# Attention heads of a cross-attention block: reciprocals of the row sums spread by GpSimd and a DMA transpose of 16-bit halves, matmuls with the values placed behind the next scores

**Trace summary.** One profiled execution on the slowest core, in us unless ns is written; L12 is line 12 of the kernel. 1 busy time (PEld: TensorE's weight loads), 2 busy tenths in 40 slices (PEclk: granted clock), 3 DMA queues, 4 the chain that ended last, 5 costly groups with the idle time before them and its releaser, 6 DMA issues. The chain is left out here.

```text
span 2008.0 us, 43654 instructions
## 1 busy us (share of the span) xinstructions
PE 1937.3 (96%) x13682; PEld 1069.4 (53%) x13682; DVE 1411.2 (70%) x2467; ACT 1161.9 (58%) x2007; POOL 667.0 (33%) x726
## 2 busy tenths in 40 slices
PE   7999988999999999999999998999999999999999
PEld 5444435666666666666666665444444444444444
DVE  5765638898988989898988986755556464546542
ACT  4333328888888888889888885532323232323321
POOL 1010005666666666666666664000000000000000
PEclk9999999999999999999999999899999999999999
DMA  6786769888887888888877885634435253434110
GB/s 224 201 223 193 219 186 251 192 201 187 204 186 191 198 190 195 190 203 186 201 189 193 194 191 127 218 120 155 136 133 171 98 193 113 144 126 149 66 42 21
DMA packets 528972, 341.49 MB, mean 170 GB/s; under 512 B 415824, under 2 KB 465104, under 8 KB 528848
## 3 DMA queue, kind: packets, MB, share of 16 engines
q1 hardware_dynamic: 510016, 295.45, 57.7%
q0 software_dynamic: 18896, 45.19, 7.2%
HBM read 216.20 MB, written 42.47 MB: 129 GB/s over the span
## 5 line engine op out<-in xcount | busy, mean ns | idle before, releaser
L955 DVE CUSTOM_DVE_ANT_0 biased<-ps_attend,skew 128x1024 f32<-128x1024 f32 x512 | 624.2, 1220 | 101.3 <-PE ps_attend L1067 89.9
L1084 PE MATMUL ps_attend<-ident,probs 128*128 128x128 f32 x3072 | 430.0, 277 | 29.6 <-ACT probs_T L1019 27.6
L1006 ACT ACTIVATE probs<-biased,neg_max 128x1024 f32<-128x1024 f32 x384 | 442.7, 1157 | 14.6 <-DVE neg_max L955 13.2
L1084 PEld LDWEIGHTS ps_attend<-ident,probs 128*128 128x128 f32 x3072 | 351.3, 141 | 154.8 <-ACT probs_T L1019 83.0
L1294 ACT ACTIVATE hidden<-ps_feed,b1T 128x512 f32<-128x512 f32 x128 | 87.9, 687 | 497.7 <-PE ps_feed L1463 497.6
L1463 PE MATMUL ps_feed<-xT,w_cut 128*128 128x512 f16 x1536 | 351.7, 380 | 4.3 <-issue 2.7
L1473 PE MATMUL ps_feed<-w_cut,h_cut 128*128 128x512 f16 x1536 | 349.8, 379 | 0.0
L1067 PE MATMUL ps_attend<-k_parts,q_parts 128*128 128x512 f16 x1024 | 309.6, 384 | 7.4 <-PEq L87 4.4
L882 POOL TENSOR_TENSOR qk_cut<-probs,qk_cut 128x1024 f16<-128x1024 f32 x128 | 275.0, 2148 | 10.6
L1047 PE MATMUL ps_attend<-probs_T,v_head 128*32 128x256 f32 x3072 | 273.4, 385 | 0.0
L1391 DVE CAST h_cut<-hidden 128x512 f16<-128x512 f32 x128 | 54.4, 425 | 281.8 <-ACT hidden L1294 281.8
(11 more groups left out here) (95 smaller groups left out, 1871.5 us busy)
## 6 DMA issues: line engine op xcount, KB each, us to landing
weights_in<-in_w SPq DMA_DIRECT2D x128, 512.0 KB, 4.8
skew<-rel_scratch SPq DMA_DIRECT2D x64, 960.0 KB, 5.6
q_parts<-q_scratch SPq DMA_DIRECT2D x64, 256.0 KB, 3.1
k_parts<-k_scratch SPq DMA_DIRECT2D x128, 128.0 KB, 2.8
c_in<-in_ctx SPq DMA_DIRECT2D x8, 1024.0 KB, 5.9
x_in<-in_x POOLq DMA_DIRECT2D x8, 1024.0 KB, 6.7
k_scratch<-qk_cut SPq DMA_DIRECT2D x32, 256.0 KB, 2.5
v_scratch<-v_out SPq DMA_DIRECT2D x32, 256.0 KB, 2.5
```

The source lines that it names most:

```text
L955: dve.tensor_tensor_reduce(out=biased[:, t % 4], in0=ps[:, 2 * (t % 2):2 * (t % 2) + 2].rearrange("p b k -> p (b k)"), in1=skew[:, p, at:a ...
L1006: act.activation(probs[:, slot_of(unit)], biased[:, unit % 4], ACT.Exp, bias=bias, scale=-1.0, accum_out=row_sum[:, par, tile:tile + 1]).t ...
L1084: ins = pe.transpose(bank[:, k * P:(k + 1) * P], probs[:, slot_of((t - LAG) % QT), kt * P:(kt + 1) * P], ident[:])
```

**Starting point.**

| | whole span | 300 to 1180 us |
|---|---|---|
| length, us | 2008.0 | 880.0 |
| PE busy, us | 1937.3 | 847.45 |
| DVE busy, us | 1411.2 | 787.30 |
| ACT busy, us | 1161.9 | 784.50 |
| POOL busy, us | 667.0 | 575.04 |
| share of the DMA engines | 57.7% + 7.2% by queue | 0.85 |
| granted clock of PE | 0.99 | 1.00 |

**Task.**

```python
def _L0_xattn_ref(q, k, v, mask, w_q, w_k, w_v, w_o, rel_emb):   # B=4, S=1024, H=16, D_K=32
    query = (q @ w_q.T)...; key_ = (k @ w_k.T)...; value = (v @ w_v.T)...   # (B, H, S, D_K)
    scores = jnp.einsum('bhqd,bhkd->bhqk', query, key_) / jnp.sqrt(jnp.float32(D_K))
    scores = scores + rel_bias.transpose(2, 0, 1)[None]      # rel_emb[q - k + S - 1]
    scores = jnp.where(mask, scores, -1000000000.0)
    attn = jax.nn.softmax(scores, axis=-1)
    x = jnp.einsum('bhqk,bhkd->bhqd', attn, value)
    return x.transpose(0, 2, 1, 3).reshape(batch, seq_len, H * D_K) @ w_o.T

x = x + _L0_xattn_ref(_layernorm(x), ctx_1024, ctx_1024, mask, ...)
x = x + _L0_ffn_ref(_layernorm(x), ...)     # 8 experts, 512 tokens each, 512 -> 2048 -> 512, gelu
```

**Patch.** The repeated reciprocals are written as 16-bit halves, turned by one more DMA transpose in each head, and put together in `spread` by GpSimd; TensorE's two transposes and ScalarE's copy fall away. The matmuls with the values move from behind the turning of a step to behind the scores of the step after it, ahead of its turning. VectorE scales the finished output one step later, and the small sum that makes `neg_max_scaled` stands ahead of VectorE's copy out of the bank. On GpSimd the split of the output stays between the splits of the two tiles, now behind the new spreading.

```diff
-        items += [("half", t, 0), ("half", t, 1)]
-        if t == 5:
-            items.append(("spread", t, 0))
+        items += [(t, 0), (t, 1)]
...
-    VALUES_NEXT = {5: (0,), 7: (1, 2, 3)}
-    VALUES_AFTER = {1: (4,), 3: (5, 6, 7)}
+    VALUES_NEXT = {6: (0,)}
+    VALUES_AFTER = {0: (1, 2, 3), 2: (4,), 4: (5, 6, 7)}
...
-        recip_rows = sb("recip_rows", [P, 2, CHUNKS, DK], F32)
+        recip_rows = sb("recip_rows", [P, 2, 2, CHUNKS, DK], U16)
+        recip_rows_T = sb("recip_rows_T", [P, 2, 2, P], U16)
...
+            def turn_reciprocals(n):
+
+                sp.wait_ge(recip_repeated, n * 2)
...
+                sp.dma_start_transpose(out=recip_rows_T[:].rearrange("p a u q -> p (a u) q"),
+                                       in_=recip_rows[:].rearrange("p a u c d -> p (a u c d)")).then_inc(recip_turned, DMA)
+
             def head(i, p):
                 n = i * 2 + p
                 if real(n, 1) and not (isinstance(n, int) and n == NH - 1):
                     scores_side(n + 1, 1 - p)
+                if real(n, 1):
+                    turn_reciprocals(n)
                 turn_probs(n, p, 0)
...
                 pool.wait_ge(recip_done, n)
                 if real(n, 2):
-                    pool.wait_ge(item_ready, count(n, spread_idx - PER))
+                    pool.wait_ge(recip_turned, (n - 1) * DMA)
                 settle(pool, pool_gate)
-                pool.tensor_copy(recip_rows[:], recip[:, 1 - p].rearrange("p (c u) -> p u c", u=2).unsqueeze(3)
-                                 .to_broadcast([P, 2, CHUNKS, DK])).then_inc(recip_repeated, 1)
+                halves = recip[:, 1 - p].bitcast(U16).rearrange("p (c u x) -> p x u c", u=2, x=2)
+                for x in range(2):
+                    pool.tensor_copy(recip_rows[:, x], halves[:, x].unsqueeze(3).to_broadcast([P, 2, CHUNKS, DK])
+                                     ).then_inc(recip_repeated, 1)
+
+            def spread_reciprocals(n, p):
+
+                pool.wait_ge(recip_turned, n * DMA)
+                if real(n, 2):
+                    pool.wait_ge(o_ready, n - 1)
+                settle(pool, pool_gate)
+                halves = spread[:, 1 - p].bitcast(U16).rearrange("p (q x) -> p x q", x=2)
+                for x in range(2):
+                    pool.tensor_copy(halves[:, x], recip_rows_T[:, x].rearrange("p u q -> p (u q)")
+                                     ).then_inc(spread_ready, 1)
...
                     if t == 2 and real(n, 1):
                         repeat_reciprocals(n, p)
+                    if t == 5 and real(n, 1):
+                        spread_reciprocals(n, p)
                     if t in (2, 6) and real(n):
                         cut_probs(n, t // 4)
...
-                    if t == LAG + 1 and real(n, 2):
+                    if t == LAG + 2 and real(n, 2):
 
                         dve.wait_ge(values_ready, n - 1)
-                        dve.wait_ge(read_act, count(n, spread_idx - PER, "act"))
+                        dve.wait_ge(spread_ready, (n - 1) * 2)
...
+                    if t in BY_DMA and real(n):
...
+                        dve.tensor_scalar(neg_max_scaled[:, p, BY_DMA[t]:BY_DMA[t] + 1], neg_max[:, col:col + 1],
+                                          PROBS_LOG_SCALE, None, ALU.add).then_inc(scaled_max, 1)
...
-                            act.copy(spread[:, 1 - p], bank[:, 0:QC]).then_inc(read_act, 1)
...
-                            for u in range(2):
-                                ins = pe.transpose(bank[:, u * P:(u + 1) * P],
-                                                   recip_rows[:, u].rearrange("p c d -> p (c d)"), ident[:])
...
                     if t in VALUES_NEXT and real(n, 1):
                         for kt in VALUES_NEXT[t]:
                             weighted_values(i if p == 1 else i - 1, 1 - p, n, kt)
                     if t in VALUES_AFTER and real(n, 2):
                         for kt in VALUES_AFTER[t]:
                             weighted_values(i - 1, p, n, kt)
+                    for idx in range(first_item[t], PER if t == QT - 1 else first_item[t + 1]):
...
+                            ins = pe.transpose(bank[:, k * P:(k + 1) * P],
+                                               probs[:, slot_of((t - LAG) % QT), kt * P:(kt + 1) * P], ident[:])
+                        ins.then_inc(item_ready, 1)
```

More of the change, by code:

```diff
@@ L34 @@
 U8 = mybir.dt.uint8
+U16 = mybir.dt.uint16
 P = 128
@@ L667, in attend_phase @@
         if (t - LAG) % QT in BY_DMA:
-            items.append(("hole", t, 0))
             continue
-        items += [("half", t, 0), ("half", t, 1)]
-        if t == 5:
-            items.append(("spread", t, 0))
+        items += [(t, 0), (t, 1)]
     PER = len(items)
@@ L676, in attend_phase @@
     ACT_HALVES = {(t, 0) for t in range(QT)} | {(6, 1)}
-    spread_idx = items.index(("spread", 5, 0))
     def item_exists_at(n, idx):
-        return items[idx][0] != "hole" and (not isinstance(n, int) or item_exists(n, idx))
+        return not isinstance(n, int) or item_exists(n, idx)
     def by_act(idx):
-        kind, t, h = items[idx]
-        return kind != "half" or (t, h) in ACT_HALVES
+        return items[idx] in ACT_HALVES
     def item_exists(n, idx):
-        kind, t, _ = items[idx]
-        behind = 1 if kind != "half" or t < LAG else 0
-        return kind != "hole" and 0 <= n - behind < NH
+        t, _ = items[idx]
+        return 0 <= n - (1 if t < LAG else 0) < NH
     def count(n, idx, engine=None):
@@ L714, in before_in_bank @@
                 m, j = m + 1, j + PER
-            if items[j][0] == "hole":
-                k -= T_BANKS
-                continue
             if not isinstance(n, int):
@@ L761, in attend_phase @@
         recip_done = sem("recip_done")
-        recip_repeated = sem("recip_repeated")
+        recip_repeated, recip_turned = sem("recip_repeated"), sem("recip_turned")
+        spread_ready = sem("spread_ready")
         scaled_max = sem("scaled_max")
@@ L829, in turn_probs @@
                                            ).then_inc(probs_turned[u], DMA)
+            def turn_reciprocals(n):
+                sp.wait_ge(recip_repeated, n * 2)
+                if not isinstance(n, int):
+                    settle(sp, sp_gate)
+                sp.dma_start_transpose(out=recip_rows_T[:].rearrange("p a u q -> p (a u) q"),
+                                       in_=recip_rows[:].rearrange("p a u c d -> p (a u c d)")).then_inc(recip_turned, DMA)
             def head(i, p):
@@ L851, in _ @@
                 head(NH // 2 - 1, p)
+            turn_reciprocals(NH)
             for p in range(2):
@@ L958, in head @@
                             accum_out=neg_max[:, col:col + 1]).then_inc(bias_done, 1)
+                    if t in BY_DMA and real(n):
+                        dve.wait_ge(bias_done, QT * n + t + 1)
+                        if real(n, 2):
+                            dve.wait_ge(probs_ready, QT * n + t - 2 * QT + 1)
+                        dve.tensor_scalar(neg_max_scaled[:, p, BY_DMA[t]:BY_DMA[t] + 1], neg_max[:, col:col + 1],
+                                          PROBS_LOG_SCALE, None, ALU.add).then_inc(scaled_max, 1)
                     if t == 1 and real(n, 1):
@@ L962, in head @@
                     for idx in range(first_item[t], PER if t == QT - 1 else first_item[t + 1]):
-                        kind, _, h = items[idx]
+                        _, h = items[idx]
                         if by_act(idx) or not item_exists_at(n, idx):
@@ L973, in head @@
                                         ).then_inc(read_dve, 1)
[L974 to L979, removed]
             loops(dve, head, True)
@@ L1008, in head @@
                     for idx in range(first_item[t], PER if t == QT - 1 else first_item[t + 1]):
-                        kind, _, h = items[idx]
+                        _, h = items[idx]
                         if not by_act(idx) or not item_exists_at(n, idx):
                             continue
-                        bank = ps[:, 4 + idx % T_BANKS]
                         act.wait_ge(item_ready, count(n, idx))
[L1014 to L1023, removed]
-                            act.copy(spread[:, 1 - p], bank[:, 0:QC]).then_inc(read_act, 1)
+                        m_par = p if t >= LAG else 1 - p
+                        unit = (t - LAG) % QT
+                        if unit == 1 and real(n, 2):
+                            act.wait_ge(values_ready, n - 1)
+                        act.copy(probs_T[:, m_par, 4 * h:4 * h + 4, columns(unit)],
+                                 ps[:, 4 + idx % T_BANKS].rearrange("p (k q) -> p k q", q=P)).then_inc(read_act, 1)
             loops(act, head, True)
@@ L1072, in head @@
                         ins.then_inc(scores_ready, 1)
[L1073 to L1087, removed]
-                            for u in range(2):
-                                ins = pe.transpose(bank[:, u * P:(u + 1) * P],
```

(15 more changed lines are left out.)

**Forecast.** No engine alone was the bound; their waits for each other were. TensorE's removed work (0.25 us) and better feeding of VectorE (0.2) gave 0.45 us a head, 29 us over 64: 2013.4 - 29 = 1984 us, range 1962 to 2008.

**Outcome.** The kernel now needs 8.5% more time.

| | before | after |
|---|---|---|
| median, us | 2013.38 (2008.99 to 2013.62) | 2186.78 (2172.47 to 2190.83) |
| ratio to before | | 1.0854, 95% interval 1.0803 to 1.0906 |
| heads in the stretch 300 to 1180 us | 60, 14.7 us each | 50, 17.6 us each |
| PE / DVE / ACT busy in it, us | 847.45 / 787.30 / 784.50 | 722.55 / 670.03 / 667.60 |
| share of the DMA engines in it | 0.85 | 0.80 |

The kernel became 8.5% slower. The number of heads is the number of loads of `skew`, one a head. With every unit less busy than before, the DMA engines included, no unit ran out of throughput: the heads wait. TensorE's granted clock in the stretch was 0.98, against 1.00 before.

The account below looks back on a forecast made before the run.

Parts of the forecast that it names:

- The bound: Attention heads, 14.7 us each: no engine bounds them by itself; VectorE, ScalarE and TensorE waiting for each other set the pace.
- The new order: Two score tiles ahead of three value tiles: VectorE loses most of its score wait, worth about 0.2 us a head.
- The work taken from TensorE and ScalarE: Reciprocals' turning (0.4 us a head) and ScalarE's copy (0.37) removed; TensorE's part worth 0.25 us a head.
- every transfer has most of a head of slack: DMA transfers in each head: queue share estimated at 90 to 95% after, not the bound, with slack for every transfer.
- below the pace: GpSimd gets three added copies of about 0.4 us a head; busy 9.6 us of 14.7, it would not set the pace.
- The landing: The added reciprocals' transpose, half the size of a head's four others, which land in 3.3 us.
- The way to the other side: Added transpose makes the DMA queue the bound, or GpSimd stalls before its splits: 0.2 us a head, 2026 us; slower 0.11.

**Why the prediction was wrong.**

The main cause: GpSimd, which works in order, waits in each head for the landing of the reciprocals' transpose (291.2 us over 50 heads) ahead of the second tile's split, and SyncE, also in order, waits for that split (185.8 us, 48 times) before it can issue the next head's loads and the next such transpose. One turn of this closed loop takes 17.5 us, where a head took 14.7: 6.1 us from the issue of the transpose to the spreading, 3.3 for the spreading and the split and store of the output, 1.2 for the high part of the second tile's split, 4.1 for that tile's two transposes, 2.8 for the issue of the next head's loads. With the spreading moved behind the split, and nothing removed, the kernel took 1981.79 us instead of 2186.78; with the reciprocals' part alone, in the old order of matmuls, 2189.81.

- **The bound.** The prediction said that no engine bounds a head by itself and that their waits for each other set the pace. True before. After the change it was again no engine, but two in-order queues and a landing.
- **The new order.** Better feeding of VectorE by the new order of the matmuls was sized at 0.2 us a head, through VectorE's 1.35 us of waiting for scores. The direction was right and the size too small: the order alone (with the earlier scaled maximum and the later scaling, but the reciprocals as before) gave 1977.86 us, 35.7 us or 0.56 us a head less than the 2013.56 us beside it. The Trainium skill, "Trainium Kernel Development and Optimization", section Performance Expectations, warns that "matmul busy time [...] is a bad metric for how close a kernel is to roofline". This trace neither bears that out nor speaks against it: TensorE was busy 847 of 880 us before, and the two more heads that the order alone brought into the stretch, at 14.1 us busy each, fit in the 33 us that were left.
- **The work taken from TensorE and ScalarE.** It was sized at 0.25 us a head on TensorE. No run shows that gain: the order alone took 1977.86 us with that work (ratio 0.9827, 0.9802 to 0.9851), and the full change with the spreading out of the way 1981.79 us without it (0.9851, 0.9829 to 0.9873). The intervals overlap. Whether the gain is zero, or is paid back by the added transfer (the queue's share rose from 92.3 to 98.6% at the same 14.2 us a head), stays open: neither the added transfer with nobody waiting for it, nor the late spreading in the old order of matmuls, was measured.
- **The failed step: "every transfer has most of a head of slack", with GpSimd's 9.6 us of 14.7 as "below the pace".** The finished `spread` has a head of slack, since VectorE reads it a head later. The wait for the landing has none: it stands in GpSimd's order between two splits, and SyncE's order turns GpSimd's delay into late loads. The prediction had this stop, in front of the splits, only as its way to the other side, at 0.2 us a head, and left it out of its sum. GpSimd was busy only 529 of 880 us after the change, 10.6 us a head, and its order still held the pace. A busy share says nothing of an engine that waits in its order for something that its own lateness delays.
- **The landing.** 3.3 us was taken over from the other transposes. This one is issued right behind the 960 KB of `skew` and lands in 5.9 us; issued ahead of the loads it lands in 2.4 us. The Trainium skill, "DMA: Bandwidth & Descriptors", section Queues, rings and completion order, says that on each DMA engine descriptors are consumed in ring order. These two landings agree with that rule. The landing was not the step that decided: with 3.3 us in place of 5.9 the turn of 17.5 us would by an estimate still be 14.9 us, no shorter than a head before.
- **The way to the other side.** For a slower kernel, at a chance of 0.11, the prediction named the DMA queue as the bound or GpSimd's stop in front of its splits, with 0.2 us a head. The first did not happen: the queue's share, estimated at 90 to 95%, was 76.8% after the change, and 98.6% in a kernel 205 us faster. The second did, at 2.7 us a head (173.4 us / 64): what the stop costs is what the loop that it closes is longer than the pace, 17.5 - 14.7 = 2.8 us.

Moving the transpose alone was no cure. Issued ahead of the loads, it took GpSimd's stop away, but put SyncE's loads behind GpSimd's copies of the reciprocals; that kernel took 2109.48 us. Its timelines show a second loop, through the load and split of the values (GpSimd stood 238.7 us for that load); no run opened it, so that part is argued.

**What to carry to other kernels.**

When a change puts a wait for a DMA into an engine that works in order, follow the loop before any sum of busy times: what stands behind the wait, which issuing queue needs it, and whether the transfer waited for is issued behind that. Add up one turn, with the landing time of the place in the queue where the transfer will stand, and hold it against the pace. If the result isn't needed until later, put the wait last in the engine's order: here that alone was worth 205 us.

**What the runs showed of the hardware.**

- The landing of a DMA transpose depends on its place more than on its size: the same 128x512 transpose of 16-bit values landed in 2.4 us ahead of a head's loads and in 5.9 us behind them, while those of twice its size took 3.3 us before the change and 4.0 us after it.
- The issue of a transpose holds SyncE as well: 1.23 us at the least for the tiles of the probabilities, up to 5.47 us before the change and 5.13 us after it. So the issuing queue's own time belongs in such a loop.
- In the fastest kernels the queue's packets took 92.3 and 98.6% of the 16 engines' time, against 81.5% before, at 62 heads instead of 60. In the first of them (the order alone) a head's transfers are those of before, yet they took 0.923 x 14.2 = 13.1 us of all engines, against 0.815 x 14.7 = 12.0. So the share is not a fixed cost of the transfers, and what room is left cannot be read from it; that packets hold each other up is a likely reason that no run shows.
